# Another route from the inputs to the first attention scores, and a reordered routing tail, in a fused attention and mixture-of-experts kernel

## What was changed

- Loads: the query and value weights are issued on ScalarE's queue behind the category matrices, no longer ahead of them. Every set of inputs has a semaphore of its own; `bk` and `bq` are issued behind the head masks, `bv` later.
- Emptying: VectorE clears `v_pad` in two halves, the first at the start and the second in step 1, in place of all of it at the start.
- Masks: the causal masks are kept once, 128 columns instead of 512, and broadcast over the four heads when TensorE reads them.
- Key slots: VectorE writes the slots of batches 0 and 1 batch by batch; the keys of batches 2 and 3 are copied by VectorE and slotted by GpSimd, where ScalarE slotted them. Several pieces use other PSUM banks.
- Order on TensorE: the key weight is folded behind the first category product, the second half of x is turned just ahead of the first scores, the values of batches 0 to 3 move from ahead of the first scores to behind those of step 1, with `condition(1)`; `project_q(1)` moves from step 1 to step 2, and `project_k` of batches 4 to 7 from step 2 to step 4.
- ScalarE copies the queries before the second half of x, and the values between steps 0 and 1.
- The routing tail: a few table operations are rewritten (`behind`), and `diffuse(4)`, `transpose_du(3)`, `score_experts(3)` and `rank_experts(3)` are put earlier. GpSimd's `repeat_du(0)`, `carry_gates(0)` and `add_output_bias(1)` are put between other splits of the weights.

```diff
-        causal_b = sb("causal_b", [T, QC, T], BF16)
-        causal_r = sb("causal_r", [T, QC, T], BF16)
+        causal_b = sb("causal_b", [T, 1, T], BF16)
+        causal_r = sb("causal_r", [T, 1, T], BF16)
...
-            def late_slots():
-                pool.wait_ge(k_low, 2)
+            def slots(half):
+
+                batches, raw = (slice(HALF, B), k_raw) if half else (slice(2, HALF), k_raw_1)
+                pool.wait_ge(k_copied, half + 1)
+                if not half:
+                    pool.wait_ge(c_slots, 1)
                 for i in range(QC):
-                    last = pool.tensor_scalar(k_slot[:, HALF:B, i, :], k_raw[:, :, :], slot_rows[:, i:i + 1], None, ALU.mult)
+                    last = pool.tensor_scalar(k_slot[:, batches, i, :], raw[:, :, :], slot_rows[:, i:i + 1], None, ALU.mult)
                 last.then_inc(k_high, 1)
...
+            empty_rows()
+            slots(0)
             second_difference()
-            empty_rows()
             routing_constants()
             pool.wait_ge(bias_done, 1)
             add_output_bias(0)
             split_w12(0)
-            late_slots()
+            slots(1)
+            add_output_bias(1)
             split_w12(1)
-            add_output_bias(1)
             channel_terms(0)
+            repeat_du(0)
             split_w12(2)
+            carry_gates(0)
             split_w12(3)
-            repeat_du(0)
-            carry_gates(0)
             channel_terms(1)
...
-            act.dma_start(proj_w[:, 0, :], wq).then_inc(in_proj, 16)
-            act.dma_start(proj_w[:, 1, :], wv).then_inc(in_proj, 16)
...
+            act.dma_start(proj_w[:, 0, :], wq).then_inc(in_wq, 16)
+            act.dma_start(proj_w[:, 1, :], wv).then_inc(in_wv, 16)
             act.dma_start(proj_w[:, 2, :], wo).then_inc(in_wo, 16)
             act.wait_ge(c_id, 2)
             nc.scalar.activation(ident_b[:, :], ident[:, :], ACT.Copy).then_inc(c_id, 1)
-
+            act.wait_ge(cols_cp, 1)
+            copy_q(0)
             act.wait_ge(xT_mm, 2)
-            nc.scalar.activation(xT[:, HALF:B, :], ps_s[0][:, 512:1024].rearrange("d (b t) -> d b t", b=HALF), ACT.Copy)\
+            nc.scalar.activation(xT[:, HALF:B, :], ps_u[:, :].rearrange("d (b t) -> d b t", b=HALF), ACT.Copy)\
                 .then_inc(xT_cp[1], 1)
-            act.wait_ge(cols_cp, 2)
-            act.wait_ge(c_slots, 1)
-            copy_q(0)
-            slots()
-            copy_v(0)
             for n in range(STEPS):
                 if n == 1:
-                    copy_q(1)
+                    copy_v(0)
...
+                if n == 2:
+                    copy_q(1)
...
-            def slots():
+            def slots(b):
 
                 dve.wait_ge(k_mm, 1)
                 for i in range(QC):
-                    last = nc.vector.tensor_scalar(k_slot[:, 0:2, i, :], ps_s[0][:, 0:256].rearrange("h (b t) -> h b t", t=T),
+                    last = nc.vector.tensor_scalar(k_slot[:, b, i, :], ps_s[0][:, T * b:T * b + T],
                                                    bk_fold[:, 0:1], slot_rows[:, i:i + 1], ALU.add, ALU.mult)
                 last.then_inc(k_low, 1)
 
-            def late_keys():
-
-                dve.wait_ge(k_mm, 3)
-                nc.vector.tensor_scalar(k_raw[:, :, :], ps_u[:, :].rearrange("h (b t) -> h b t", t=T), bk_fold[:, 0:1],
-                                        None, ALU.add).then_inc(k_low, 1)
+            def copy_keys(half):
+
+                raw, bank = (k_raw, ps_u[:, :]) if half else (k_raw_1, ps_t[:, 0:256])
+                dve.wait_ge(k_mm, half + 2)
+                nc.vector.tensor_scalar(raw[:, :, :], bank.rearrange("h (b t) -> h b t", t=T), bk_fold[:, 0:1],
+                                        None, ALU.add).then_inc(k_copied, 1)
+
+            def empty_values(half):
+                first = HALF * QC * half
+                nc.vector.memset(v_pad[:, first:first + HALF * QC, :], 0.0).then_inc(c_zero, 1)
...
+            slots(0)
+            slots(1)
+            copy_keys(0)
...
-                if m == 0:
+                if m == 1:
                     bias_h(1)
                     add_bias()
-                if m == 1:
+                    empty_values(1)
+                    dve.wait_ge(c_iota, 2)
+                    nc.vector.tensor_copy(expert_f[:, :, :], expert_i[:, :, :]).then_inc(cast_done, 1)
                     prepare_coefficients()
-                if m == 2:
-                    late_keys()
+                if m == 4:
+                    copy_keys(1)
                 if m % 4 == 3 and m >= 7:
...
             norm_y(4)
+            count_first()
             diffuse_along(3)
             diffuse(3)
-            count_first()
             what_first_leave()
             rank_experts(2)
             rest_of_x(0)
             diffuse_along(4)
+            diffuse(4)
             find_places(2)
             rest_of_x(1)
-            diffuse(4)
             silu(0)
             gate_hidden(0)
             rest_of_x(2)
             for t in range(1, TILES):
                 if t == FIRST:
                     rest_of_x(SECOND)
-                silu(t)
                 if t == 1:
                     rank_experts(3)
+                silu(t)
                 if t == 2:
...
+                    if half == 0 and b == 0:
+                        fold_keys()
                 last.then_inc(hT_mm, 1)
+
+            def fold_keys():
+                pe.wait_ge(fold_cp, 1)
+                pe.wait_ge(in_wk, 16)
+                mm(ps_t[:, 512:640], wk_nat[:, :], fold[:, :], start=True, stop=True).then_inc(wk_mm, 1)
...
-                        mm(s_bank(n, i)[32 * c:32 * c + 32, :], ident_b[r:r + 32, r:r + 32], mask[r:r + 32, :, :],
+                        mm(s_bank(n, i)[32 * c:32 * c + 32, :], ident_b[r:r + 32, r:r + 32],
+                           mask[r:r + 32, :, :].to_broadcast([32, QC, T]),
...
             project_k(0, 2, ps_s[0][:, 0:256])
-            pe.wait_ge(proj_cp, 2)
-            pe.wait_ge(cb_cp, 1)
-            pe.wait_ge(xT_cp[1], 1)
+            pe.wait_ge(proj_cp, 1)
             project_q(0)
             project_k(2, 2, ps_t[:, 0:256])
-            project_v(0)
+
+            pe.wait_ge(wk_cp, 2)
+            pe.wait_ge(cols_cp, 1)
+            pe.wait_ge(in_wv, 16)
+            nc.tensor.transpose(ps_m[:, 128:256], proj_w[:, 1, :], ident[:, :])
             pe.wait_ge(in_wo, 16)
-            nc.tensor.transpose(ps_m[:, 128:256], proj_w[:, 2, :], ident[:, :]).then_inc(wo_tr, 1)
+            nc.tensor.transpose(ps_m[:, 256:384], proj_w[:, 2, :], ident[:, :]).then_inc(wo_tr, 1)
+
+            pe.wait_ge(proj_cp, 1)
+            transpose_x(1)
             pe.wait_ge(c_id, 3)
             pe.wait_ge(c_causal, 6)
 
             experts = {}
             for m in range(STEPS):
                 scores(m)
-                if m == 0:
+                if m == 1:
+                    project_v(0)
                     condition(1)
                     pe.wait_ge(wo_cp, 1)
-                    mm(ps_m[:, 256:384], cols_in[:, 2:3].to_broadcast([D, T]), proj_wT[:, 2, :],
+                    pe.wait_ge(in_bv, 16)
+                    mm(ps_m[:, 384:512], cols_in[:, 2:3].to_broadcast([D, T]), proj_wT[:, 2, :],
                        start=True, stop=True).then_inc(bv_mm, 1)
-                if m == 1:
+                if m == 2:
                     project_q(1)
-                if m == 2:
+                if m == 4:
                     pe.wait_ge(q_cp, 2)
                     project_k(HALF, HALF, ps_u[:, :])
                 if m == 3:
...
+            transpose_du(3)
             expert_up(0, experts[0])
             turn_x(2)
-            transpose_du(3)
+            score_experts(3)
```

More of the change, by code:

```diff
@@ L195, in adaln_attention_reaction_moe @@
         left = sb("left", [1, E])
+        behind = sb("behind", [1, E])
         apart = sb("apart", [1, E])
@@ L237, in adaln_attention_reaction_moe @@
         in_cond_w = [sem(f"in_cond_w{b}") for b in range(B)]
+        in_cats = sem("in_cats")
         in_cond_b = sem("in_cond_b")
-        in_proj = sem("in_proj")
+        in_wq = sem("in_wq")
+        in_wv = sem("in_wv")
+        in_bv = sem("in_bv")
         in_wo = sem("in_wo")
@@ L271, in adaln_attention_reaction_moe @@
         wk_mm = sem("wk_mm")
+        cols_mm = sem("cols_mm")
         wk_cp = sem("wk_cp")
@@ L512, in _ @@
             pool.dma_start(cat_i[:, :], category.rearrange("(a b) -> a b", a=1).to_broadcast([CATS, B]))\
-                .then_inc(in_cond_b, 16)
+                .then_inc(in_cats, 16)
             pool.dma_start(cond_b_sb[:, :], cond_b).then_inc(in_cond_b, 16)
             pool.iota(part_i[:, :], pattern=[[0, 1]], base=0, channel_multiplier=1).then_inc(c_iota, 1)
-            pool.iota(expert_i[:, :, :], pattern=[[0, 4], [1, E]], base=0, channel_multiplier=0).then_inc(c_iota, 1)
-            for i, v in enumerate((bk, bq, bv)):
```

(90 more changed lines are left out.)

44 lines of the change are left out of this document (20 added, 24 removed).

## The computation

```python
h  = einsum('bsd,bdh->bsh', x, W[cat]) + b[cat][:, None, :]        # one matrix per batch, by category
q, k, v = h @ Wq.T + bq, h @ Wk.T + bk, h @ Wv.T + bv              # 16 heads of 8
q_lr, k_lr = q . Wq_lsr, k . Wk_lsr                                # per head, rank 32
attn = softmax(causal(q_lr . k_lr / sqrt(32)))
x  = x + (attn . v) @ Wo.T + bo
du = zX * lap_x(x) + zY * lap_y(x) + zR * x * (1 - x)              # reflecting edges
w, experts = softmax(top_2(du @ Wg))                               # 8 experts
x  = x + sum over the 2 experts e of w_e * ((silu(du @ W1[e]) * (du @ W2[e])) @ W3[e])
```

## Where the time went without the edit

| | |
|---|---|
| time, median of 3 runs | 140.33 us (139.95 to 140.49) |
| the profiled execution | 140.48 us, its span 138.7 us |
| PE (TensorE matmuls) busy | 120.1 us, 87% |
| DVE (VectorE) busy | 96.9 us, 70% |
| ACT (ScalarE) busy | 91.3 us, 66% |
| POOL (GpSimd) busy | 94.5 us, 68% |
| chain that ended last | PE 47%, DMA 11%, SyncE's queue 11%, issue 11%, DVE 9%, POOL 6%, ACT 3% |

### Its profile

How to read it: one execution, slowest core, us unless ns; L and a number is a source line. 1 busy time by engine, 2 the same in 40 slices (tenths; PEclk the granted TensorE clock), 3 DMA queues, 4 the chain that set the end, 5 groups by cost and what they waited for, 6 DMA issues and landing times.

```text
span 138.7 us, 3592 instructions
## 1 busy us (share of the span) xinstructions
PE 120.1 (87%) x1035; PEld 83.4 (60%) x1035; DVE 96.9 (70%) x269; ACT 91.3 (66%) x383; POOL 94.5 (68%) x167
## 2 busy tenths in 40 slices
PE   5989999999999779999999988898899999995000
PEld 5868634456664546565587867676588887874000
DVE  4957568887788998699899768669276757682012
ACT  0231899999997968899987435555477767764000
POOL 6989886999959980773586648677756656567400
PEclk9999999999999999999999999999999999999555
DMA  2659999099999000011010124112633311511052
GB/s 69 168 161 279 225 243 277 25 576 288 277 288 288 25 0 0 5 38 43 20 40 19 46 60 112 42 62 72 176 97 97 108 43 40 159 44 38 0 151 78
DMA packets 13357, 16.57 MB, mean 120 GB/s; under 512 B 2196, under 2 KB 12056, under 8 KB 13241
## 3 DMA queue, kind: packets, MB, share of 16 engines
q1 hardware_dynamic: 10009, 13.27, 33.0%
q0 software_dynamic: 1632, 2.24, 6.6%
q10 hardware_dynamic: 1696, 0.82, 2.0%
HBM read 13.31 MB, written 9.59 MB: 165 GB/s over the span
## 4 chain that ended last, share of the span: by engine, by line
PE 47%; DMA 11%; SPq 11%; issue 11%; DVE 9%; POOL 6%; ACT 3%; POOLq 0%; DVEq 0%
PE ps_s L1333 10%; PE ps_t L1346 8%; POOL y_lines L663 6%; SPq L460 5%; PE ps_m L1364 5%; SPq L464 4%; DMA x_tiles<-sorted_du 3%; PE ps_s L1329 3%; PE ps_t L1507 3%; DMA x_nat<-in_x_dram 3%; DMA w_nat<-y_lines 2%; ACT probs L771 2%; DVE probsT L912 2%; PE ps_s L1483 2%; DMA y_lines<-xT,x_tiles 2%
## 5 line engine op out<-in xcount | busy, mean ns | idle before, releaser
L771 ACT ACTIVATE probs<-ps_s,neg_max 128x128 f32<-128x128 f32 x128 | 45.8, 419 | 4.6 <-DVE neg_max L904 4.6
L771 ACT ACTIVATION_READ_ACCUMULATOR probs<-ps_s,neg_max 128x1 f32 x128 | 32.2, 259 | 0.0
L663 POOL DMA_INDIRECT y_lines<-w_nat,x_tiles x24 | 23.8, 993 | 12.2 <-issue 8.9
L904 DVE TENSOR_REDUCE neg_max<-ps_s 128x4 f32<-128x512 f32 x32 | 20.8, 685 | 8.6 <-PE ps_s L1333 8.6
L656 POOL DMA_INDIRECT sorted_du<-pay,place_i x16 | 15.8, 986 | 7.1 <-issue 3.5
L1507 PE MATMUL ps_t<-w_sb,hiddenT 128*128 (+1 forms) x100 | 16.9, 291 | 2.1 <-ACT hiddenT L824 1.8
L1507 PEld LDWEIGHTS ps_t<-w_sb,hiddenT 128*128 128x128 f32 x100 | 13.5, 190 | 8.4 <-issue 6.2
L1333 PE MATMUL ps_s<-k_slot,qT 32*128 32x512 f32 x64 | 18.0, 640 | 0.0
L1346 PE MATMUL ps_t<-ident,probs 128*128 128x128 f32 x128 | 16.9, 275 | 0.0
L1346 PEld LDWEIGHTS ps_t<-ident,probs 128*128 128x128 f32 x128 | 14.2, 141 | 4.0 <-issue 2.0
L912 DVE COPY probsT<-ps_t 128x512 f32<-128x512 f32 x25 | 16.1, 678 | 0.6 <-PE ps_t L1346 0.6
(11 more groups left out here) (270 smaller groups left out, 249.6 us busy)
## 6 DMA issues: line engine op xcount, KB each, us to landing
sorted_du<-blank_rows SPq DMA_DIRECT2D x1, 5850.0 KB, 23.2
w_nat<-in_L_ffn_W_dram SPq DMA_DIRECT2D x2, 1024.0 KB, 9.0
x_tiles<-sorted_du SPq DMA_DIRECT2D x25, 65.0 KB, 1.9
w_nat<-y_lines SPq DMA_DIRECT2D x3, 256.0 KB, 3.1
x_nat<-in_x_dram SPq DMA_DIRECT2D x2, 256.0 KB, 3.5
cond_w_sb<-in_L_cond_W_dram SPq DMA_DIRECT2D x6, 64.0 KB, 2.5
y_lines<-w_nat,x_tiles POOLq DMA_INDIRECT x24
out_dram<-x_nat SPq DMA_DIRECT2D x3, 128.0 KB, 1.8
```

The lines of the kernel that those rows point to most:

```text
L663: pool.indirect_dma_start(out=y_lines, out_offset=bass.IndirectOffsetOnAxis(ap=x_tile(t)[:, D:D + 1].bitcast(I32), axis=0), in_=y_tile(t), ...
L771: last = nc.scalar.activation(probs[:, n % 3, i, :], ps_s[z][:, T * i:T * i + T], ACT.Exp, bias=neg_max[:, z, i:i + 1], accum_out=row_sum[ ...
L904: nc.vector.tensor_reduce(neg_max[:, n % 2, QC * i:QC * i + QC], s_bank(n, i).rearrange("i (c j) -> i c j", c=QC), AX, ALU.max, negate=True)\
```

## On the chip

New time over old: 1.0132, so slower.

The changed kernel takes 1.0132 times as long as the kernel before (95% interval 1.007 to 1.0194): 140.22 us before, and in this measurement 142.39 us after, so slower by about 1.9 us (1.32% of 140.22 us) where 139.5 us, a gain of 0.8 us, was forecast. Times are medians of all executions, while ratios leave out those in a slower state that any kernel falls into now and then (here one of four, 144.51 us; without it the median is 142.08 us). The profiled execution took 141.43 us and was the fastest of the changed kernel; its span is 139.7 us against 138.7 us, so the trace shows less loss than the median does.

The account below looks back on a forecast made before the run. It took TensorE, ScalarE and VectorE together to hold the first half of attention. 1.8 - 1.07 - 0.1 gave about 0.6 us, plus 0.2 us in the tail: 140.33 - 0.8 = 139.5 us, range 138.2 to 140.9.

Parts of the forecast that it names:

- The first scores about 1.5 us earlier: Set-up: the new order of loads and slots brings the first scores, ending at 16.14 us, about 1.5 us earlier.
- The category products: Set-up: with x's load and ScalarE's slots off the way, these can start about 1 us earlier.
- the eight slot operations: Set-up: slots written per batch are eight smaller operations and take back perhaps 0.3 us.
- the second exponentials, 1.8 us: Early attention on ScalarE: their end, at 23.43 us, moves up by 1.8 us by the earlier start.
- 0.1 us for what this delays: Step 1 on VectorE: half of the 4.33 us emptying, 2.2 us, moves in; 0.1 us taken for what it delays.
- The way to the other side: Step 1: VectorE's work holds step 2's row maxima over 1 us, GpSimd late for diffusion; about 141.3 us; slower: 0.20.
- The slower outcome: Whole kernel: slower than before, chance 0.20, against 0.52 faster and 0.28 within 0.5%.
- Minus 1.07 us for the key projection in step 4: Step 4 on TensorE, without a gap: the key projection of batches 4 to 7 moves in and costs 1.07 us.
- The tail: Last scatters wait 0.81 us for places; earlier ranking can free 0.5 us, counted as 0.2 us for the row table.

Follow-up runs that it names:

- the execution with the clock full up to 27 us: Nine idle transposes put on TensorE just ahead of the first scores, against the changed kernel: 143.63 us against 139.28 us for the kernel before, ratio 1.0255.

## Looking back

### Why the prediction was wrong

The main cause of the measured outcome, 1.3% slower, is VectorE's queue in step 1 of the attention. Into it the change put the second half of the emptying of `v_pad` (2.19 us) and an index cast, ahead of the row maxima of step 2, and by the value projection and `condition(1)` ahead of it on TensorE it delayed the start of that queue. The maxima started at 24.59 us and not at 21.38, and ScalarE's exponentials, on which every later step hangs, waited for them. With nothing but that half of the emptying moved to GpSimd, the kernel took 139.08 us, 0.9951 times the kernel before (0.987 to 1.0031), and the maxima started at 21.48; the stall of the small operations behind the emptying (1.32 us) went with it.

Point by point:

- The first scores about 1.5 us earlier: right, by two misses that cancel. They start 1.43 us earlier (13.58 against 15.01 us). The category products start 2.1 us earlier (7.47 against 9.58 us) where about 1 us was expected, and the eight slot operations took 2.64 us against 1.90 for four, 0.7 us more where 0.3 was expected; TensorE stood still for 0.98 us behind them.
- That this start carries through to the second exponentials, 1.8 us: it came out at 1.4 us (ScalarE was through with them at about 22 us, against 23.43), but it was not the end that mattered, since the next exponentials then stood still for over 3 us.
- "0.1 us for what this delays", said of VectorE's 2.2 us of emptying in step 1: this is the step that failed. The emptying has 2.19 us as expected, but VectorE had no gap for it before the next row maxima, which now came 3.2 us later than in the kernel before. The term should have been worked out as a queue: `condition(1)` until 19.7, the bias, the emptying until 23.3, then the cast and the coefficients. In the kernel before, the exponentials of step 2 began at 23.43 and its maxima at 21.38, and the maxima of the first four heads take 0.68 us, which leaves room for little over 1 us. The split of the emptying alone, put into the kernel before, cost 1.0 us (ratio 1.0071, 1.0034 to 1.0108).
- The cast and the coefficients were counted as nothing. Behind the emptying they meet GpSimd's sum and weight splits, and took 1.32 us together where the coefficients had taken 0.2 us; with them moved to step 3 the ratio fell from 1.0132 to 1.0061, with overlapping intervals.
- The way to the other side that the prediction named (VectorE's work in step 1 holds the row maxima of step 2 by more than 1 us, about 141.3 us) is what happened, in its first half. Its second half, that GpSimd with its added key slots would be late for diffusion, did not: the slots took 3.64 us, but GpSimd's part was done at 46.39 us and VectorE turned to diffusion at 46.95, straight behind work of its own. The slower outcome was given too small a chance, 0.20, and the order of the rows at hand could have told it.
- Minus 1.07 us for the key projection in step 4: about right, and not what decided the outcome. From the scores of step 4 to those of step 5 the changed kernel takes 3.90 us and the kernel before 2.99 us. The kernel with the emptying on GpSimd also takes 3.90 us there, and has no loss. With both projections back in the earlier steps the trace ran 0.72 us ahead of the changed kernel's from step 5 to step 10, and lost it when the clock fell a second time; that kernel took 143.5 us, ratio 1.0262 (1.0164 to 1.036).
- TensorE's granted clock was not in the prediction. From about 15.5 to 18.9 us it was at 1.2 GHz. There the value projection took 2.01 us, against 1.09 us in an execution with the clock full in that stretch, and from the scores of step 1 to those of step 2 it was 5.20 us against 3.80 us. That is a large part of why the gain of the set-up is gone by step 2, and it is 1 us of the late start of VectorE's queue. It is not the main cause: with the emptying on GpSimd the clock fell in the same place and the loss was gone (four executions at a mean clock of 0.953 to 0.970 took 138.86 to 139.26 us), and in the execution with the clock full up to 27 us the row maxima of step 2 started at 25.13 us, later still. But all six profiled executions of kernels with the changed set-up had such a stretch somewhere before step 11, and the kernel before had none in its own. The two other executions of the changed kernel on which its ratio rests had a mean clock of 0.940 and 0.944 against 0.959 in the profiled one, and took 142.7 and 142.08 us against 141.43. What share of the 1.9 us comes from a lower clock there is not shown.
- The tail: 0.5 us was to be freed from a wait of 0.81 us ahead of the last scatters, by ranking earlier. The same 0.81 us stands in the changed kernel, where the last places were ready at 89.44 us, before GpSimd was through with its own gates at 89.49 us, as its timeline shows:

```profile
89.14 0.35 POOL L656 TENSOR_SCALAR pay<-gap_t 128x2 f32<-128x2 f32 x2
90.29 0.99 POOL L667 DMA_INDIRECT sorted_du<-pay,place_i  x1 [0.81 <-POOL pay L656]
```

The wait was thus read wrongly: it did not hang on the places, and nothing was freed there. On the other hand GpSimd's new order was worth about 1 us that the prediction did not count: the two diffusion terms on VectorE took 0.52 us and not 1.54 us, and with the old order back they took 1.76 us, the scores of step 10 started 1.3 us later, and the ratio was 1.0234 (1.0134 to 1.0334), an interval that overlaps the changed kernel's (1.007 to 1.0194).

From the scores of step 15 to the end of the span the profiled execution wins back another 1.4 us (2.38 us late at step 15, 1.0 us late at the end). What part of the tail's reordering does this was not tried; the ratio, worth 1.9 us, shows less of it.

The stalls of VectorE beside GpSimd agree with the Trainium skill, "SBUF — State Buffer", section "Who interferes with whom": an operation of VectorE with two inputs in SBUF contends with one of GpSimd that reads SBUF, and a cast or a scalar operation in a two-port mode does too. The diffusion terms (two inputs) at 0.52 and 1.76 us, and the index cast at 0.19 and 1.40 us, bear that out; the row maxima, read from PSUM, took 1.2 to 1.3 us for the two in every trace.

### What to carry to other kernels

When work moves out of a set-up stage, write down the whole queue of the engine that receives it, with start times, up to the first instruction that another engine waits for, and compare with the slack there (here 2 us of emptying against 1.3 us of slack). A long operation ahead of small ones also moves these in time, and on VectorE it matters what GpSimd does at that moment. Clearing work with no deadline belongs on an engine that has a gap: GpSimd waited 4.7 us at the very place where it took the emptying for 2.24 us and ended the loss. And where a clock that falls is a suspect, look at it along the whole span: the run made to keep it up at 15.5 us had a fall of the same length at 27.1 us.

### What the runs showed of the hardware

- A VectorE operation on 128x8 elements with two SBUF inputs, 0.16 us in the kernel before, had a span of 2.86 us beside GpSimd's sum (1.25 us) and casts (four in 1.42 us). It stood through several GpSimd instructions in a row, not one. The Trainium skill, "SBUF — State Buffer", section "SBUF: two separate sides", says that the one that started first holds the shared ports for its whole instruction. By that the wait should have ended with the sum at the latest, at 24.16 us, and it ended at 25.2 us.
- TensorE's granted clock fell to 1.2 GHz for a little over 3 us in all six profiled executions that share the changed set-up: in four at about 15.5 to 15.9 us (in one of them again at 53.5 us), in one at 27.1 us, behind a pause of 3.27 us, and in one at 50.9 us. All but one of the six had the same pause of 0.98 us ahead of the first scores. In the two in which it fell late the first scores started at 14.22 and 14.23 us, in the other four at 13.58 to 13.78. What decides it was not settled.
- The time follows the mean granted clock even among executions of one kernel: of the kernel before, in one series, four executions at 0.966 to 0.976 took 138.95 to 139.28 us, and two at 0.953 and 0.957 both took 140.97 us.
- An indirect DMA of GpSimd behind another started after 0.30 us of idle time; the first of the last set, behind an operation on the gates, started after 0.81 us in all eight traces, whether its places were ready 0.5 us ahead of it (the kernel before) or 0.85 us (the changed kernel).
